# New engine order in the b and d edge passes of a GNN kernel, and the low part of the sums accumulated by TensorE

### What is the reference?

```python
h = jnp.concatenate([f, dsum[rows_dom]], axis=-1) @ W_unite + b_unite
h = jax.nn.relu(_bn(h, g1, be1))                     # pass b makes h per edge ...
s = jax.ops.segment_sum(h, rows_dom, num_segments=n)   # ... and sums it by destination
msg = jax.ops.segment_sum(s[src_e], dst_e, num_segments=n)
h2 = jnp.concatenate([h, msg[rows_dom]], axis=-1) @ W_gconv + b_gconv
h2 = jax.nn.relu(_bn(h2, g2, be2))                   # pass d makes h2 per edge ...
agg = jax.ops.segment_sum(h2, rows_src, num_segments=n)  # ... and sums it by source
```

### What does the change do?

A gather now gives 2 x 64 columns. The third 64 columns of each operand (the low part) are a matmul of their own with the same stationary, which adds onto the first 64 columns in PSUM. In pass b 16 gather matmuls stand for 8, in pass d 24 for 12. A tile's sums fill one bank and not two; pass d now has two of these banks in turn, where it had one pair, and its gather waits for the sum of two tiles back and not of the last. VectorE makes one addition a tile and not two. The order inside the rounds is new on all engines, and in pass d the sum and its parts move one round earlier.

```diff
-        ZB = {"b": (2, 4), "d": (4, 4)}
+        ZB = {"b": (2, 3), "d": (4, 5)}
...
             # GpSimd, pass b: low_part now ahead of the add of e_a
...
             # VectorE, round_b (round_d alike, its lags 2, 3 now 1, 2)
-                if u is not None:
-                    dve.wait_ge(S("b_c"), u + 1)
-                    V.tensor_tensor(z_view(e_t), z_view(e_c[:, u4 % 2]), z_of("b", u4, 1), ALU.add).then_inc(S("b_t"), 1)
                 if n is not None:
                     ...
                     V.tensor_scalar(e_oST[:, b % 2, :], e_srow[:, b % 2, :], pcol[:], None, ALU.is_equal)
+                    V.tensor_scalar(e_oDT[:, b % 2, :], e_drow[:, b % 2, :], pcol[:], None, ALU.is_equal).then_inc(S("b_tr"), 1)
+                if n is not None:
+                    wait_count(dve, S("b_sc"), n - 3)
+                    scatter_onehots(dlf, n, s4).then_inc(S("b_o"), 1)
                 if u is not None:
-                    dve.wait_ge(S("b_t"), u + 1)
+                    dve.wait_ge(S("b_c"), u + 1)
                     wait_count(dve, S("b_hi"), u - 1)
-                    V.tensor_tensor(z_view(e_s...), z_view(e_t), z_of("b", u4, 2), ALU.add).then_inc(S("b_s"), 1)
+                    wait_count(dve, S("b_r"), u - 1)
+                    V.tensor_tensor(e_s..., e_c[:, u4 % 2], z_of("b", u4, 1), ALU.add).then_inc(S("b_s"), 1)
                 if v is not None:
                     ...                                            # e_r, unchanged
-                if n is not None:
-                    wait_count(dve, S("b_sc"), n - 3)
-                    scatter_onehots(dlf, n, s4).then_inc(S("b_o"), 1)
...
             # ScalarE, round_b: was high_part(u), first_sum(n), copy of e_a (w), middle_part(v)
             #           now     copy of e_a (w), first_sum(n), high_part(u), middle_part(v)
             # ScalarE, round_d: was e_hT(n), first_sum lag 1, high_part lag 2, middle_part lag 3
             #           now     first_sum lag 1, e_hT(n), high_part lag 1, middle_part lag 2
...
             # TensorE, round_b: the gather of tile n now ahead of the scatter of tile n - 3
-                        nc.tensor.matmul(o, e_oST[:, s4 % 2, e], Pp[:, bass.ds(sbs[k] * 3 * D, 3 * D)], start=True, stop=False)
-                        last = nc.tensor.matmul(o, e_oDT[:, s4 % 2, e], Qp[:, bass.ds(db * 3 * D, 3 * D)], start=False, stop=True)
+                        nc.tensor.matmul(o, e_oST[:, s4 % 2, e], Pp[:, bass.ds(sbs[k] * 3 * D, 2 * D)], start=True, stop=False)
+                        nc.tensor.matmul(o[:, 0:D], e_oST[:, s4 % 2, e], Pp[:, bass.ds(sbs[k] * 3 * D + 2 * D, D)], start=False, stop=False)
+                        nc.tensor.matmul(o, e_oDT[:, s4 % 2, e], Qp[:, bass.ds(db * 3 * D, 2 * D)], start=False, stop=False)
+                        last = nc.tensor.matmul(o[:, 0:D], e_oDT[:, s4 % 2, e], Qp[:, bass.ds(db * 3 * D + 2 * D, D)], start=False, stop=True)
...
             # TensorE, round_d: the order stays (transposes, scatter, gather); 24 matmuls in place of 12, split alike
-                    wait_count(pe, S("d_s"), u)
+                    wait_count(pe, S("d_s"), u - 1)
```

More of the change, by code:

```diff
@@ L363, in build @@
         PAD = slice(N, NP)
-        ZB = {"b": (2, 4), "d": (4, 4)}
+        ZB = {"b": (2, 3), "d": (4, 5)}
         def z_of(p, s4, j):
-            at = ZB[p][s4 % 2]
-            return ps[:, at:at + 2, 0:6 * D].rearrange("p b (k j d) -> p b k j d", j=3, d=D)[:, :, :, j, :]
+            return ps[:, ZB[p][s4 % 2], :].rearrange("p (k j d) -> p k j d", j=2, d=D)[:, :, j, :]
         def z_view(ap):
-            return ap.rearrange("p (b k) d -> p b k d", b=2)
+            return ap
         def z_tile(p, s4, k):
-            return ps[:, ZB[p][s4 % 2] + k // 2, (k % 2) * 3 * D:(k % 2 + 1) * 3 * D]
+            return ps[:, ZB[p][s4 % 2], k * 2 * D:(k + 1) * 2 * D]
         def table(eng, at, size, most):
@@ L464, in round_b @@
             def round_b(i, b):
+                v, v4, _ = stage_of(i, b, 2)
+                if v is not None:
+                    low_part("b", v, v4)
                 w, w4, _ = stage_of(i, b, 4)
@@ L470, in round_b @@
                     nc.gpsimd.tensor_tensor(NT_[2][:, col], NT_[2][:, col], e_a[:, w4 % 2, :], ALU.add).then_inc(S("b_add"), 1)
-                v, v4, _ = stage_of(i, b, 2)
-                if v is not None:
-                    low_part("b", v, v4)
             after(pool, "PQp")
@@ L1068, in round_b @@
                     V.tensor_scalar(e_oST[:, b % 2, :], e_srow[:, b % 2, :], pcol[:], None, ALU.is_equal)
+                    V.tensor_scalar(e_oDT[:, b % 2, :], e_drow[:, b % 2, :], pcol[:], None, ALU.is_equal).then_inc(S("b_tr"), 1)
+                if n is not None:
+                    wait_count(dve, S("b_sc"), n - 3)
+                    scatter_onehots(dlf, n, s4).then_inc(S("b_o"), 1)
                 if u is not None:
-                    dve.wait_ge(S("b_t"), u + 1)
+                    dve.wait_ge(S("b_c"), u + 1)
                     wait_count(dve, S("b_hi"), u - 1)
-                    V.tensor_tensor(z_view(e_s[:, u4 % 2, :].rearrange("p (k d) -> p k d", d=D)), z_view(e_t), z_of("b", u4, 2), ALU.add).then_inc(S("b_s"), 1)
-                if n is not None:
-                    V.tensor_scalar(e_oDT[:, b % 2, :], e_drow[:, b % 2, :], pcol[:], None, ALU.is_equal).then_inc(S("b_tr"), 1)
+                    wait_count(dve, S("b_r"), u - 1)
+                    V.tensor_tensor(e_s[:, u4 % 2, :].rearrange("p (k d) -> p k d", d=D), e_c[:, u4 % 2], z_of("b", u4, 1), ALU.add).then_inc(S("b_s"), 1)
                 if v is not None:
@@ L1087, in round_d @@
                 n, s4, i4 = stage_of(i, b, 0)
[L1088 to L1092, removed]
+                u, u4, _ = stage_of(i, b, 1)
+                v, v4, _ = stage_of(i, b, 2)
                 if n is not None:
@@ L1096, in round_d @@
                     V.tensor_scalar(e_oDT[:, b % 2, :], e_drow[:, b % 2, :], pcol[:], None, ALU.is_equal).then_inc(S("d_tr"), 1)
+                    wait_count(dve, S("d_sc"), n - 3)
+                    scatter_onehots(slf, n, s4).then_inc(S("d_o"), 1)
                 if u is not None:
-                    dve.wait_ge(S("d_t"), u + 1)
+                    dve.wait_ge(S("d_c"), u + 1)
                     wait_count(dve, S("d_hi"), u - 1)
-                    V.tensor_tensor(z_view(e_s[:, u4 % 2, :].rearrange("p (k d) -> p k d", d=D)), z_view(e_t), z_of("d", u4, 2), ALU.add).then_inc(S("d_s"), 1)
+                    wait_count(dve, S("d_r"), u - 1)
+                    V.tensor_tensor(e_s[:, u4 % 2, :].rearrange("p (k d) -> p k d", d=D), e_c[:, u4 % 2], z_of("d", u4, 1), ALU.add).then_inc(S("d_s"), 1)
                 if v is not None:
@@ L1105, in round_d @@
                                            scalar=0.0, in1=part(v4, 0), op0=ALU.max, op1=ALU.subtract).then_inc(S("d_r"), 1)
-                if n is not None:
-                    wait_count(dve, S("d_sc"), n - 3)
-                    scatter_onehots(slf, n, s4).then_inc(S("d_o"), 1)
             dve.wait_ge(S("b_add"), M)
@@ L1158, in _ @@
             mark(V.tensor_copy(wc2p[D:P, 2, :], wc2p[0:D, 0, :]), "Rp")
-            long_rounds(dve, round_d, 3)
+            long_rounds(dve, round_d, 2)
             after(dve, "accd")
@@ L1311, in round_b @@
             def round_b(i, b):
[L1312 to L1318, removed]
                 w, w4, _ = stage_of(i, b, 4)
@@ L1323, in round_b @@
                     nc.scalar.activation(e_a[:, w4 % 2, :], ps[:, w4 % 2, 0:D], ACT.Copy).then_inc(S("b_cp"), 1)
+                n, s4, _ = stage_of(i, b, 0)
+                if n is not None:
+                    first_sum("b", n, s4)
+                u, u4, ui = stage_of(i, b, 1)
+                if u is not None:
+                    wait_count(act, S(f"b_out{u4}"), ui * 16)
+                    high_part("b", u, u4)
                 v, v4, _ = stage_of(i, b, 2)
@@ L1338, in round_d @@
             def round_d(i, b):
+                u, u4, _ = stage_of(i, b, 1)
+                if u is not None:
+                    first_sum("d", u, u4)
                 n, s4, _ = stage_of(i, b, 0)
@@ L1343, in round_d @@
                     nc.scalar.activation(e_hT[:, s4 % 2, :], ps[:, 6 + s4 % 2, 0:HP // 2].bitcast(bf16), ACT.Copy).then_inc(S("d_hT"), 1)
[L1344 to L1347, removed]
                 if u is not None:
                     high_part("d", u, u4)
-                v, v4, _ = stage_of(i, b, 3)
+                v, v4, _ = stage_of(i, b, 2)
                 if v is not None:
                     middle_part("d", v, v4)
-            long_rounds(act, round_d, 3)
+            long_rounds(act, round_d, 2)
             std("bnt_std", cols[:, 3:4], cols[:, 1:2], "bnt_var")
@@ L1613, in round_b @@
             def round_b(i, b):
+                n, s4, _ = stage_of(i, b, 0)
+                if n is not None:
+                    db, sbs = blocks_of(pe, n)
+                    pe.wait_ge(S("b_tr"), n + 1)
```

(21 more changed lines are left out.)

### What does the profiler show before the change?

How to read it: one execution, slowest core, us unless ns; L and a number is a source line. 1 busy time by engine, 2 the same in 40 slices (tenths; PEclk the granted TensorE clock), 3 DMA queues, 4 the chain that set the end, 5 groups by cost and what they waited for, 6 DMA issues and landing times. The chain is left out here.

```text
span 9578.8 us, 175193 instructions
## 1 busy us (share of the span) xinstructions
PE 5938.6 (62%) x41118; PEld 4548.2 (47%) x41119; DVE 4784.9 (50%) x14686; ACT 1635.8 (17%) x4790; POOL 3177.5 (33%) x3830
## 2 busy tenths in 40 slices
PE   2222214388888888787566666666666666665776
PEld 2222212277777777772444444443445444443222
DVE  7343335877767754446545454444443444444233
ACT  2000000011111111110222222211222222221000
POOL 2888870077777754440122222210111111110000
PEclk9999999998888865558566666676655566665887
DMA  1111113066666689984344333352221212221875
GB/s 40 25 27 27 24 29 56 12 147 141 137 136 139 137 104 92 95 99 157 79 95 95 95 95 95 95 189 80 57 57 56 57 56 56 57 56 44 342 292 209
DMA packets 901799, 928.93 MB, mean 97 GB/s; under 512 B 156112, under 2 KB 822800, under 8 KB 901303
## 3 DMA queue, kind: packets, MB, share of 16 engines
q1 hardware_dynamic: 614162, 778.23, 26.7%
q0 software_dynamic: 73216, 51.39, 10.5%
q10 hardware_dynamic: 214352, 98.41, 3.6%
HBM read 641.69 MB, written 284.95 MB: 97 GB/s over the span
## 5 line engine op out<-in xcount | busy, mean ns | idle before, releaser
L454 POOL DMA_INDIRECT WK<-y_d,WK x1488 | 1458.6, 980 | 465.0 <-issue 433.5
L461 POOL TENSOR_TENSOR WK<-WK 128x256 bf16<-128x256 f32 x744 | 515.8, 693 | 2432.7 <-ACT WK L1309 2432.7
L435 POOL DMA_INDIRECT slots<-small x800 | 997.5, 1247 | 239.1 <-issue 239.1
L1484 PE MATMUL ps<-WK 128*128 128x128 f32 x2976 | 789.9, 356 | 409.0 <-DVE WK L849 245.7
L849 DVE SCALAR_TENSOR_TENSOR WK<-WK,ps 128x256 f32<-128x256 f32 x1488 | 707.5, 475 | 384.1 <-DMA A_ds<-WK 224.3
L1408 PE MATMUL ps<-WK 25*125 25x25 f32 x1600 | 343.6, 381 | 859.5 <-DVE WK L704 859.5
L1621 PE MATMUL ps<-WK 128*128 128x64 bf16 x4464 | 407.1, 228 | 680.2 <-POOL WK L461 680.2
L1484 PEld LDWEIGHTS ps<-WK 128*128 128x128 f32 x2976 | 585.3, 244 | 496.9 <-DVE WK L849 446.1
L1689 PE MATMUL ps<-WK 128*128 128x64 bf16 x4464 | 447.9, 222 | 552.3 <-POOL WK L461 521.1
L1257 ACT ACTIVATE WK<-WK 128x64 f32<-128x64 f32 x1488 | 395.8, 336 | 2288.3 <-DMA WK<-y_d,WK 1596.8
L1408 PEld LDWEIGHTS ps<-WK 25*125 25x125 f32 x1600 | 338.8, 326 | 864.3 <-DVE WK L704 434.1
(11 more groups left out here) (334 smaller groups left out, 13361.3 us busy)
## 6 DMA issues: line engine op xcount, KB each, us to landing
WK<-dlrow_d SPq DMA_DIRECT2D x1116, 128.0 KB, 3.1
WK<-A_sd SPq DMA_DIRECT2D x125, 832.0 KB, 7.8
WK<-A_sd SPq DMA_DIRECT2D x125, 768.0 KB, 7.7
A_ds<-WK ACTq DMA_DIRECT2D x1488, 64.0 KB
A_sd<-WK SPq DMA_DIRECT2D x1488, 64.0 KB
h_d<-WK SPq DMA_DIRECT2D x372, 192.0 KB, 1.9
WK<-h_d SPq DMA_DIRECT2D x372, 192.0 KB, 3.1
WK<-slrow_d SPq DMA_DIRECT2D x372, 128.0 KB, 3.4
```

Of the source, the lines that this page charges most:

```text
L435: nc.gpsimd.indirect_dma_start(out=slots, out_offset=bass.IndirectOffsetOnAxis(ap=idx[:, b, k:k + 1], axis=0), in_=rec[:, b, k, :], in_off ...
L454: nc.gpsimd.indirect_dma_start(out=l_y[:, slot, k, :], out_offset=None, in_=table, in_offset=bass.IndirectOffsetOnAxis(ap=l_idx[:, slot, k ...
L461: nc.gpsimd.tensor_tensor(part(s4, 2), e_r[:, s4 % 2, :].rearrange("p (k d) -> p k d", d=D), part(s4, 1), ALU.subtract).then_inc(S(p + "_l ...
L1484: nc.tensor.matmul(ps[:, 5 + j, at:at + P], b_oS[:, b % 2, e], b_oD[:, s4, e], start=True, stop=True)
```

### How fast was the old version?

| | us |
|---|---|
| time, median of 3 runs | 9601.37 (9596.07 to 9607.28) |
| the profiled execution | 9580.53 (span 9578.8) |
| busy in the span: TensorE, VectorE, ScalarE, GpSimd | 5938.6, 4784.9, 1635.8, 3177.5 |
| pass b, round by round | `first_sum` (L1300) starts at 5400.71, 5405.26, 5410.21 |
| pass b, moved by DMA for a tile | 128 + 128 + 192 KB, at 95 GB/s in the windows from 4920 to 6360 |
| pass d, round by round | `first_sum` starts at 6800.25, 6806.19, 6811.56 |
| granted TensorE clock, windows of pass b and of pass d | 0.61 to 0.62, and 0.59 to 0.65 |

### What was expected?

A loop through all engines, none full, was taken to bound both passes, then TensorE. Saving 1.2 us a round (b 1.8 less 0.6, d 1.4 less 0.2), two times 372 rounds, takes 893 off 9601: 8710 us, range 8480 to 9050.

### What happened to the run time?

Faster: a run takes 14.3% less time than it did.

The changed kernel takes 8233.62 us (median of 4 runs, 8224.03 to 8244.89) against 9604.33 us before: a ratio of 0.8574, 95% interval 0.8559 to 0.8589. It is faster by 1371 us, and the forecast of 8710 us, with its range of 8480 to 9050, was too slow.

The account below looks back on a forecast made before the run.

Parts of the forecast that it names:

- the loop: Both passes: gather, ScalarE copy, middle part, GpSimd low part, scatter, next gather; TensorE idles 1.78 us (b), 1.46 us (d) a round.
- the loop was the limit and the order cuts it: Both passes: no engine is full; older tiles' parts get made under other work, removing TensorE's 1.78 and 1.46 us idle.
- b goes from 4.8 to 3.6 us a round and d from 5.8 to 4.6: Round times of both passes: each falls by 1.2 us, over 372 rounds a pass.
- -1.8 + 0.6 us in b and -1.4 + 0.2 us in d: TensorE's round: idle time lost (1.8, 1.4 us) and time given back to added instructions (0.6, 0.2 us).
- The 893 us of the forecast: Both passes together: two times 372 times 1.2 us saved, off 9601 us.
- splitting the gather into matmuls of 128 and of 64 columns costs instructions: Gathers of both passes: work hardly grows in columns but in instructions, giving back 0.6 us in b, 0.2 in d.
- The way to a slower kernel: Every added matmul pays 0.22 us issue: 8 in b eat 1.78 us, 12 in d cost 2.64; about 10040 us, chance 0.04.
- the dropped VectorE addition was not on the path: VectorE loses an addition that was not what TensorE waited for at the end of the loop; no size given.
- TensorE becomes the limit: Both passes after the change: TensorE bounds the rounds, at 3.6 us in b and 4.6 us in d.

### Why was the prediction wrong: the loop was right, the clock was left out?

**The main cause.** The time fell from 9604 to 8234 us because the new order of the stages takes the making of the parts out of the loop that TensorE waited on; with these waits gone the granted clock rose from 0.62 to 0.93 in b and from 0.61 to 0.96 in d, and most of TensorE's other work got shorter too. With the new order alone, and the low part still a third column, the kernel took 8158 us; with the new columns, banks and one addition less, but the old order, it took 9813 us. Where the changed kernel was made to wait again for the low part of one tile later, in pass b alone, it took 8933 us, and in pass d alone 9402 us.

**That the loop was the limit and the order cuts it** (right). The wait ahead of the scatter, 1.78 us in b and 1.46 us in d, is gone from the trace after, and it came back, 1.83 and 2.16 us, with that one longer wait. One reading in it was off by an instruction: in b ScalarE's next instruction after the copy is not the middle part but another copy of 0.22 us, at 5405.54 us, and the middle part starts at 5405.65; the loop is the same.

**That b goes from 4.8 to 3.6 us a round and d from 5.8 to 4.6** (wrong in size: 3.41 and 3.54 us). The sum changed a round by the wait and by the added instructions, -1.8 + 0.6 us in b and -1.4 + 0.2 us in d. The step that failed is that it left the rest of TensorE's work at the pace of the trace before. That pace belongs to a granted clock of 0.59 to 0.65, which stood in its rows, and it did not ask what set this clock. The table shows what a round of TensorE is made of, the mean in us of some 240 to 340 rounds in the middle of each pass, reckoned from the starts of the matmuls:

| | before | after | new order alone | before, waits filled |
|---|---|---|---|---|
| b: wait ahead of the scatter | 1.84 | 0.01 | 0.00 | 0.47 |
| b: scatter | 1.46 | 1.11 | 1.18 | 0.99 |
| b: wait ahead of the gather | 0.00 | 0.28 | 0.70 | 0.00 |
| b: gather | 1.53 | 2.01 | 1.43 | 1.43 |
| d: wait ahead of the scatter | 1.40 | 0.12 | 0.15 | 0.47 |
| d: transposes | 0.84 | 0.49 | 0.45 | 0.40 |
| d: scatter | 1.29 | 1.22 | 1.24 | 1.23 |
| d: gap ahead of the gather | 0.54 | 0.59 | 0.59 | 0.59 |
| d: gather | 1.73 | 1.13 | 0.99 | 1.09 |

In d the gather was to grow by 0.2 us and fell by 0.60, though it has 24 matmuls and not 12, and the transposes, put at no change, fell by 0.35. This is the larger part of the miss: 4.6 - 3.54 = 1.06 us a round, 394 us in 372 rounds, of 8710 - 8234 = 476 us. In b the forecast came near in part by luck: b's scatter fell by 0.35 us, and a new wait ahead of the gather, mostly for VectorE, took back 0.28 of it; neither is in the sum.

The waits had set the clock. With only these filled by matmuls on zeros, in the kernel before and its old loop (last column; the fillers themselves are left out of it), the clock rose from 0.62 to 1.00 in b and from 0.61 to 0.96 in d, the same parts of the round got shorter, and the time fell by 423 us to 9177 us. The 893 us of the forecast and these 423 us make 1316 of the 1371 us measured. That is a check of the size and no more, since the two act on each other, and by pass it fits less well: 1.2 + 0.45 against 1.42 us a round in b, 1.2 + 0.68 against 2.25 in d.

The Trainium skill, "TensorE: Matmul & The Clock Gate", section "A second HAM failure mode: psum-queue depth-cycling", tells of another kernel in which short idle times between groups of matmuls make the clock swing between its two levels. This case's traces agree: with waits of 1.4 to 1.8 us in each round the mean granted clock is 0.61 to 0.62, and within one gather of pass d of the kernel before, matmuls of 192 columns start 0.08 us apart at 6810.1 us, the pace of the higher level, and 0.16 us apart from 6810.7 us on, that of the lower:

```profile
6810.02 0.24 PE L1701 MATMUL ps<-wc2p,WK 128*128 128x192 bf16 x1 [0.61 <-issue]
...
6810.10 0.24 PE L1702 MATMUL ps<-wc2p,WK 128*128 128x192 bf16 x1
...
6810.84 0.36 PE L1701 MATMUL ps<-wc2p,WK 128*128 128x192 bf16 x1
...
6811.00 0.36 PE L1702 MATMUL ps<-wc2p,WK 128*128 128x192 bf16 x1
```

**That splitting the gather into matmuls of 128 and of 64 columns costs instructions, 0.6 us a round in b and 0.2 us in d** (right for TensorE). In the new order the gather with the split takes 0.58 us more in b and 0.14 us more in d than without. The whole kernel pays only 8234 - 8158 = 76 us, as in b the wait ahead of the gather is shorter by 0.42 us with the split; VectorE has one addition less there, but no run changed that addition alone. In the old order the split, the banks and one addition less cost 9813 - 9600 = 214 us together. The way to a slower kernel, every added matmul paying 0.22 us of issue, did not come about: in the new order the eight in b cost 0.07 us each and the twelve in d 0.01 us each.

**That the dropped VectorE addition was not on the path** (right for the old loop). In the kernel before, each wait ahead of the scatter ended with GpSimd, and the kernel with the new order alone, at 8158 us, makes both additions. In the new order VectorE is nearer to the path: in pass b TensorE waited for it 241.2 us (from 4680 to 5830 us) with both additions and 89.8 us (from 4680 to 5870 us) with one.

**That TensorE becomes the limit** (right). After the change it is the busiest engine in both passes, 1068 of 1268 us in b and 981 of 1318 us in d.

### What carries over to other kernels?

When TensorE waits a little in every round, look at the granted clock of the stretch before its remaining work is carried into a sum: taking away the waits can also shorten what is left, here the transposes of d from 0.84 to 0.49 us. In a software pipeline, follow one round of the loop across all engines and ask which stage of an *older* tile stands in program order between a tile's result and the next start; to move that stage added no instruction here, as the kernel with the new order alone issues 41118 matmuls, like the one before. A bundle of changes is worth taking apart: the order brought 1442 us, and the split gather with its banks and the saved addition cost 76 us of it.

### What did the runs show of the hardware that was not expected?

Matmuls that compute nothing can pay: 6 of 512 columns and 7 of 384 columns a round took 423 us off the old kernel, by the clock alone.

Not all of TensorE's work follows the clock. The scatter of d, 12 matmuls of 64 columns whose place in PSUM comes from a register, takes 1.29 us at a clock of 0.61 and 1.22 to 1.24 us at 0.96 to 1.00, while the transposes next to it go from 0.84 us to between 0.40 and 0.49. What holds the scatter was not tried.

VectorE's one-hot comparisons (four of 128x128 bf16) took 0.73 us in pass b before, at a time when GpSimd did not work, and 1.27 us after, where GpSimd's subtraction of 0.67 us runs at the same time (they start at 5402.82 and 5402.74 us). Where the changed kernel had to wait again in pass b for the low part of one tile later, GpSimd's work falls into another stretch and the same four take 0.74 us. The rows before and with that wait:

```profile
5407.36 0.73 DVE L1055 TENSOR_SCALAR WK<-iotab,dlf 128x128 bf16<-128x128 bf16 x4
5307.95 0.74 DVE L1054 TENSOR_SCALAR WK<-iotab,dlf 128x128 bf16<-128x128 bf16 x4 [3.86 <-PE ps L1633]
```

The new order put the two side by side. What that costs at the end was not tried: TensorE is the busiest engine in both passes after, and only some of its rounds in b wait for VectorE.

In pass b after, the rounds do not keep one pace: the clock is 0.86 to 0.89 in the windows from 4680 to 5160 us and 0.95 to 0.99 from 5160 to 5880 us, with 263 and 296 to 297 ScalarE instructions (four a round) in 240 us, that is 3.65 and 3.24 us a round. The trace shows one difference: in the first stretch the two row loads of a tile take 4.0 and 4.6 us from issue to landing and VectorE waits 99.6 us for them in 130 rounds; later they take 3.0 and 3.3 us, and it waits 29.7 us in 219 rounds. In the kernel before, these loads were slower in the same stretch too, 3.9 and 4.4 against 3.0 and 3.3 us, so the new order did not bring that. Why they land later there, and whether this alone holds the pace, was not tried.
